# Where a one-column square root is computed: ScalarE (logarithm and exponential) or GpSimd (power)

## The chip, the cores and the metric

The kernel runs on the 8 cores of one Trainium2 chip, one sequence of the batch per core and no traffic between cores. The metric is the device time of the slowest core, in microseconds (us).

## The reference

One layer of an adaptive-normalisation transformer block over x of shape (8, 2048, 1024): a conditioning vector gives six modulation rows, a layer norm with shift and gain feeds a 16-head attention, and a ternary-weight linear layer on quantised activations follows. What matters here is the attention:

```python
scores = jnp.einsum('bhqd,bhkd->bhqk', q * scale, k * scale)
weights = jax.nn.softmax(scores.astype(jnp.float32), axis=-1)
out = jnp.einsum('bhqk,bhkd->bhqd', weights, v)
```

A softmax may subtract any number from the scores of a row without changing its result. The kernel subtracts a bound that is cheap to have: the product of the largest query norm of a block and the largest key norm of a head pair, which no score can exceed. That bound is the "guard" of this document. The norms come as squares, so a square root is needed: the guard is minus one eighth of the root of (largest squared query norm times largest squared key norm), one number that stands in all 128 partitions.

## The kernel before

It is written for the five engines by hand, each with its own program and explicit semaphores. Stages: modulation rows and layer norms (to about 150 us), projections of the first head pair, then the attention loop, then output projection, second norm and ternary layer.

The attention loop has 512 steps, s = 0 to 511: 8 head pairs p of 64 steps, each of 4 query blocks qb of 512 rows, each of two heads of 8 steps. TensorE runs it in groups of two steps (m), each group opened by a wait for the exponential of step 2m (`s_exp`). A group holds two score steps (L828 and L829, two matmuls side by side in the two halves of the array, into one of three PSUM pairs), the weights-times-values matmuls of earlier steps (L838), and a share of filler work: in every 8 steps, called an eight h here, one unit u = h of the projection of the next head pair's queries or keys (L858), the squared norms of the unit before (L868), in the first 16 eights also part of the value projection (L879), and in a few eights the broadcast of a modulation row (L893, L897).

ScalarE does one exponential per step (L440): 128x1024 scores from PSUM, scaled by 0.125 and with a column of `negB`, the guard, as its bias, written to one of seven `pr` buffers. Before the first step of each query block it waits until that block's guard is there (`s_nb`).

The guard of number e = 4p + qb is made in two parts. VectorE reduces the squared norms of a unit to one column (L639) and, if the unit was a block of queries, multiplies it by the key maximum into `gpr` (L573, `s_g`); it first waits until the root of the guard before has been read (`s_gs`). Then `guard_root` takes the root. Before the change it stands on ScalarE (L421 to L429): a logarithm into `gln`, a drain, an exponential with scale 0.5 into `gsq`, a drain, a copy with scale -0.125 into a column of `negB`. Guards 0 and 1 are made ahead of the loop. The other 30 are taken inside it at a place written out by hand: after step 8u + 14 for the first block of a head pair (due two steps later, at step 64p), after step 8u + 20 for the other three (due 4, 12 and 20 steps later).

GpSimd does little arithmetic: two memsets, and in the last stage a bias addition per tile (L347). Its queue issues DMAs in the attention loop, in a loop over h that follows the eights: the rows of the modulation matrix (`mod_load`, L317, each waiting for VectorE's sum of the row two before, `s_ma`), the next head pair's weights (`load_qk`, L293, at h = 3, 11, ...), and a few single loads.

Of the kernel before, what the change touches and what calls it, by code (L numbers as in the profile page):

```python
# [5 lines left out]
F32 = mybir.dt.float32  # L6
BF16 = mybir.dt.bfloat16
I32 = mybir.dt.int32
AF = mybir.ActivationFunctionType
ALU = mybir.AluOpType  # L10
# [14 lines left out]
def build_nc():  # L25
# [16 lines left out]
    def sb(name, shape, dt, kb):  # L42
        return nc.alloc_sbuf_tensor_at(name, shape, dt, offset=BASE + int(kb * KB)).ap()
# [51 lines left out]
    def small(name, shape, dt):  # L95
        n = int(np.prod(shape[1:])) * (2 if dt == BF16 else 4)
        t = sb(name, shape, dt, cur[0] / KB)
        cur[0] += -(-n // 32) * 32
        return t
# [9 lines left out]
    epsc = small("epsc", [128, 1], F32)  # L109
# [16 lines left out]
    nq = small("nq", [128, 2], F32)  # L126
    mk = small("mk", [128, 2], F32)
    gpr = small("gpr", [128, 1], F32)
    gln = small("gln", [128, 1], F32)
    gsq = small("gsq", [128, 1], F32)  # L130
    negB = small("negB", [128, 8], F32)
    gbr = small("gbr", [128, 8], F32)
# [11 lines left out]
    def bank2(a):  # L144
        return PS[:, a:a + 2, :].rearrange("p a b -> p (a b)")
# [18 lines left out]
    s_e, s_const, s_one, s_acc = sem("e"), sem("const"), sem("one"), sem("acc")  # L164
# [6 lines left out]
    s_sqr, s_np, s_nm, s_g, s_gs, s_nb = (sem("sqr"), sem("np"), sem("nm"), sem("g"),  # L171
                                          sem("gs"), sem("nb"))
# [14 lines left out]
    def unit(u):  # L187
        p, k = u // 8, u % 8
        if k < 2:
            return 0, p, k + 2  # L190
        if p == 7:
            return None
        return (1, p + 1, k - 2) if k < 6 else (0, p + 1, k - 6)
# [5 lines left out]

    PART = ((5, 18, 0), (2, 26, 1), (4, 36, 0), (3, 48, 0))  # L200
    PARTW = {w + kc: (n, kc, j) for n, (_, w, j) in enumerate(PART) for kc in range(8)}

    SPREAD = {32: (1, 0, 0), 33: (2, 0, 1), 34: (3, 0, 2), 35: (4, 1, 0), 36: (5, 1, 1),
# [5 lines left out]
    with nc.Block() as blk:  # L209
# [73 lines left out]
        @blk.gpsimd  # L283
        def _(g):
            g.dma_start(gcol[:, :], g_h.rearrange("o (k p) -> p (o k)", p=128),
                         allow_slow_non_contiguous=True).then_inc(d_gb, 16)
            g.dma_start(bcol[:, :], be_h.rearrange("o (k p) -> p (o k)", p=128),
                         allow_slow_non_contiguous=True).then_inc(d_gb, 16)
            g.dma_start(wsb[:, :], ws_h.partition_broadcast(128)).then_inc(d_ws, 16)

            def load_qk(p):
                for w, wh in enumerate((wq_h, wk_h)):
                    g.dma_start(wqk[:, p % 2, w, :, :],  # L293
                                wh[:, p * 128:(p + 1) * 128].rearrange("(k r) c -> r k c", r=128)
                                ).then_inc(d_qk[p % 2], 16)


            g.memset(vt0[:, :, :, 64:128], 1.0)
            g.wait_ge(s_acc, 10)
            load_qk(0)  # L300
            for i in range(8, NT):
                if i == 12:
                    g.wait_ge(s_acc, 16)
                g.dma_start(xt[i][:, :], x_h[i * 128:(i + 1) * 128, :]).then_inc(d_x[i], 16)
            g.dma_start(wv[:, :, :], wv_h[:, 0:512].rearrange("(k r) c -> r k c", r=128)
                        ).then_inc(d_v[0], 16)
            g.dma_start(wv2[:, :, :], wv_h[:, 512:1024].rearrange("(k r) c -> r k c", r=128)
                        ).then_inc(d_v[1], 16)
            g.wait_ge(s_y, 6)
            g.memset(vt1[:, :, :, 64:128], 1.0).then_inc(s_one, 1)  # L310
            g.wait_ge(s_y, 12)
            load_qk(1)

            def mod_load(part, kc, n):
                if n >= 2:
                    g.wait_ge(s_ma, n - 1)
                g.dma_start(wst2[:, n % 2, :],  # L317
                            wm_h[kc * 128:(kc + 1) * 128, part * D:(part + 1) * D]
                            ).then_inc(d_m[n % 2], 16)

            for h in range(58):
                if h == 32:

                    g.wait_ge(s_vl, 20)
                    g.dma_start(gbias[:, :], fb_h.partition_broadcast(128)).then_inc(d_fb, 16)
                if h == 34:
                    g.wait_ge(s_pv, 256)
                    for b in range(2):
                        g.dma_start(pk[:, b, :], pk_h[b * 128:(b + 1) * 128, :]).then_inc(d_pk, 16)
                if h + 2 in PARTW:  # L330
                    n, kc, _ = PARTW[h + 2]
                    mod_load(PART[n][0], kc, 8 * n + kc)
                if h % 8 == 3 and h < 48:

                    g.wait_ge(s_fp, h - 1)
                    load_qk(h // 8 + 2)

            g.wait_ge(s_fe, 58)
            for kc in range(8):
                if kc >= 4:  # L340
                    g.wait_ge(s_wo, kc - 3)
                g.dma_start(wos[:, kc % 4, :], wo_h[kc * 128:(kc + 1) * 128, :]
                            ).then_inc(d_wo[kc % 4], 16)

            for k in range(NT):
                g.wait_ge(s_h2, k + 1)
                g.tensor_tensor(x1[:, k % 7, :], x1[:, k % 7, :], gbias[:, :], ALU.add  # L347
                                ).then_inc(s_xg, 1)

        @blk.scalar  # L350
        def _(a):
# [30 lines left out]
            for it in range(10):  # L382
# [7 lines left out]
                if it >= 3 and it % 2 == 1:  # L390
                    b = (it - 3) // 2
                    c = slice(b * 512, (b + 1) * 512)
# [9 lines left out]
                if it < 8:  # L402
                    c = slice(2 * it, 2 * it + 2)
# [5 lines left out]
                    for i in (2 * it, 2 * it + 1):  # L409
                        if i >= 3:  # L410
                            a.wait_ge(d_t[i % 3], 16 * (i // 3))
                        a.activation(yr[:, i % 3, :], xt[i][:, :], AF.Identity,
                                     bias=nm2[:, i:i + 1], scale=r2[:, i:i + 1]).then_inc(s_y, 1)
# [4 lines left out]
                    for n in range(16, 20):  # L418
                        value_out(n)

            def guard_root(e):  # L421

                c = 4 * (e // 4 % 2) + e % 4
                a.wait_ge(s_g, e + 1)
                a.activation(gln[:, :], gpr[:, :], AF.Ln, bias=epsc[:, 0:1]).then_inc(s_gs, 1)
                a.drain()
                a.activation(gsq[:, :], gln[:, :], AF.Exp, scale=0.5)
                a.drain()
                a.activation(negB[:, c:c + 1], gsq[:, :], AF.Copy, scale=-0.125).then_inc(s_nb, 1)  # L429

            guard_root(0)
            guard_root(1)
            for s in range(NS):
                p, qb = s // 64, (s // 16) % 4
                if s % 16 == 0:
                    a.wait_ge(s_nb, s // 16 + 1)
                a.wait_ge(s_qk, s + 1)
                if s >= 7:
                    a.wait_ge(s_pv, s - 6)
                a.activation(pr[:, s % 7, :], bank2(2 * (s % 3)), AF.Exp,  # L440
                             bias=negB[:, 4 * (p % 2) + qb:4 * (p % 2) + qb + 1],
                             scale=0.125).then_inc(s_exp, 1)

                for lag in (14, 20):
                    u = (s - lag) // 8
                    if (s - lag) % 8 == 0 and u >= 0 and unit(u) is not None:
                        w, up, ub = unit(u)
                        if w == 0 and lag == (14 if ub == 0 else 20):
                            guard_root(4 * up + ub)
            for k in range(NT + 1):  # L450
                if k < NT:
                    a.wait_ge(s_x1, k + 1)
# [9 lines left out]
                if k >= 1:  # L462
                    i = k - 1
                    a.wait_ge(s_as, i + 1)
                    if i >= 2:
# [3 lines left out]
                                 bias=magc[:, 0:1], scale=asc[:, i:i + 1]).then_inc(s_z, 1)  # L469
                    a.wait_ge(s_z, i + 1)  # L470
                    a.activation(q8[:, i % 2, :], zr[:, i % 2, :], AF.Identity,
                                 bias=nmagc[:, 0:1]).then_inc(s_q, 1)

        @blk.vector
        def _(v):
            v.memset(epsc[:, :], EPS)
            v.memset(onec[:, :], 1.0)
            v.memset(magc[:, :], MAGIC)
            v.memset(nmagc[:, :], -MAGIC)
            v.memset(onesb[:, :], 1.0)  # L480
# [44 lines left out]
            for it in range(10):  # L525
# [9 lines left out]
                if it < 8:  # L535
                    c = slice(2 * it, 2 * it + 2)
# [85 lines left out]
            for h in range(64):  # L622
# [11 lines left out]
                u = h - 1  # L634
                if u >= 0 and unit(u) is not None:
                    w, up, ub = unit(u)
# [8 lines left out]
                if unit(h) is not None:  # L645
                    w, up, ub = unit(h)
# [21 lines left out]
                if h in SPREAD:  # L668
                    m, _, hf = SPREAD[h]
                    c = slice(512 * hf, 512 * hf + 512)  # L670
# [41 lines left out]
            for k in range(NT + 5):  # L712
# [14 lines left out]
                if k < NT:  # L727
                    c = slice(k, k + 1)
# [7 lines left out]
                if 1 <= k <= NT:  # L736
                    c = slice(k - 1, k)
# [5 lines left out]
                if k < NT:  # L743
                    c = slice(k, k + 1)
# [265 lines left out]
```

## Time and profile before

| | us |
|---|---|
| runs shown | 883.09 and 948.01, median 915.55 |
| the profiled execution | 883.55, span of its slowest core 881.8 |
| spans of its cores | 864.1 to 881.8 |
| attention loop on core 7, first to last exponential | 156.79 to 729.5 |
| ScalarE busy, VectorE busy, TensorE busy, GpSimd busy | 674.1, 598.2, 763.4, 92.5 |

The profile is that of core 7, the slowest. The loop is 65 % of the span, and TensorE and ScalarE are both near 97 % busy in most of it; which of them sets the pace in a stretch is seen from their waits and from the distance of like instructions in the timeline. TensorE's busy time counts a matmul until its modelled end, so that short waits behind it don't show as idle time; the distance between the starts of two groups shows them.

### The profile page before, as it was taken

The numbers are of one execution on the slowest core, as the hardware profiler recorded it, in microseconds if no ns is written. First come the engines' busy times: TensorE is split into PE (matmuls) and PEld (weight loads), VectorE is DVE, ScalarE is ACT, GpSimd is POOL, SyncE is SP. The second block draws the span as 40 slices with busy tenths as digits, with TensorE's granted clock in tenths as the row PEclk, the third lists the DMA queues.
The fourth block names the chain that finished last, engine by engine and source line by source line (L and its number), as shares of the span: only waits on it lengthen the run. The fifth ranks groups of instructions, "written<-read, shape, count | busy, mean of one in ns | idle before, by whom it ended". The sixth has DMA issues, their size and how long they took to land.

```text
span 881.8 us, 12421 instructions; the slowest of 8 cores (864.1 to 881.8 us)
## 1 busy us (share of the span) xinstructions
PE 763.4 (87%) x3552; PEld 268.0 (30%) x3552; DVE 598.2 (68%) x914; ACT 674.1 (76%) x820; POOL 92.5 (10%) x94
## 2 busy tenths in 40 slices
PE   0860899999999999999998999999999778879877
PEld 0320343333333332322323322232322223334332
DVE  6067743346665667776777877878786666788885
ACT  1015684789999999999998999999999992455442
POOL 2030100000010001001011001000000001322331
PEclk9975688889999999999999999999999998889999
DMA  7989354020040003323443124314212241345534
GB/s 212 306 224 187 49 72 73 7 34 10 13 87 7 11 18 72 91 67 81 84 153 61 31 84 88 90 36 103 74 44 94 66 139 41 91 147 176 151 88 167
DMA packets 85249, 79.98 MB, mean 91 GB/s; under 512 B 63296, under 2 KB 71488, under 8 KB 85184
## 3 DMA queue, kind: packets, MB, share of 16 engines
q1 hardware_dynamic: 59024, 46.16, 19.7%
q0 software_dynamic: 26160, 33.04, 16.4%
q8 instruction: 30, 0.49, 0.2%
q14 instruction: 35, 0.29, 0.1%
HBM read 60.31 MB, written 8.39 MB: 78 GB/s over the span
## 4 chain that ended last, share of the span: by engine, by line
PE 68%; DVE 12%; ACT 7%; issue 5%; DMA 5%; SPq 2%; DVEq 1%; ACTq 1%
PE PS L838 24%; PE PS L828 15%; PE PS L858 11%; PE PS L776 5%; ACT pr L440 4%; PE PS L972 3%; DMA wst<-wmod 3%; PE PS L868 2%; PE PS L764 2%; DVE x L718 2%; DVE hr L751 2%; DVE hr L748 2%; DMA x2T<-yr 2%; PE PS L879 2%; ACT jkb L455 2%
## 5 line engine op out<-in xcount | busy, mean ns | idle before, releaser
L440 ACT ACTIVATE pr<-PS,negB 128x1024 bf16<-128x1024 f32 x512 | 528.7, 1124 | 23.5 <-PE PS L829 22.3
L838 PE MATMUL PS<-pr,vt 128*128 128x512 bf16 x1024 | 258.9, 387 | 0.3 <-DVE nq L639 0.2
L838 PEld LDWEIGHTS PS<-pr,vt 128*128 128x128 bf16 x1024 | 87.7, 99 | 155.4 <-issue 83.8
L858 PE MATMUL PS<-x2T,wqk 128*128 128x512 bf16 x464 | 130.1, 383 | 0.6 <-DVE vt L627 0.6
L591 DVE RECIPROCAL rt<-rt 128x256 f32<-128x256 f32 x64 | 111.6, 1745 | 0.3
L584 DVE COPY ot<-PS 64x512 f32<-64x512 f32 x64 | 44.1, 689 | 99.5 <-PE PS L838 98.6
L828 PE MATMUL PS<-q_st,k_st 64*128 64x512 bf16 x256 | 77.9, 384 | 14.8 <-ACT pr L440 13.9
L828 PE MATMUL PS<-q_sw,k_sw 64*128 64x512 bf16 x256 | 77.4, 382 | 7.3 <-ACT pr L440 7.3
L829 PE MATMUL PS<-q_sw,k_sw 64*128 64x512 bf16 x256 | 78.3, 386 | 0.0
L829 PE MATMUL PS<-q_st,k_st 64*128 64x512 bf16 x256 | 77.6, 384 | 0.0
L972 PE MATMUL PS<-wtf,qT 128*128 128x512 bf16 x256 | 61.8, 399 | 16.9 <-DVE x L725 16.8
L956 PE MATMUL PS<-wop,attn 128*128 128x512 bf16 x256 | 61.0, 394 | 7.3 <-DVE x L718 7.2
L455 ACT ACTIVATE jkb<-x 128x1024 bf16<-128x1024 f32 x16 | 16.9, 1057 | 57.5 <-DVE x L718 57.5
L858 PEld LDWEIGHTS PS<-x2T,wqk 128*128 128x128 bf16 x464 | 40.4, 97 | 60.8 <-issue 28.4
L317 POOL DMA_DIRECT2D wst<-wmod x32 | 19.1, 599 | 363.5 <-DVE macc L607 205.9
L764 PE MATMUL PS<-wst,scb 128*128 128x512 f32 x64 | 33.9, 697 | 25.4 <-DMA wst<-wmod 25.4
L776 PE MATMUL PS<-wv,x2T 128*128 128x512 bf16 x192 | 52.0, 436 | 0.0
L347 POOL TENSOR_TENSOR x<-x,gbias 128x1024 f32<-128x1024 f32 x16 | 37.7, 2354 | 123.2 <-DVE hr L751 123.2
L585 DVE COPY rt<-PS 64x512 f32<-64x512 f32 x64 | 44.1, 689 | 0.9
L787 PE MATMUL PS<-x2T,wqk 128*128 128x512 bf16 x48 | 14.9, 475 | 34.4 <-DVE x2T L513 34.4
L972 PEld LDWEIGHTS PS<-wtf,qT 128*128 128x128 bf16 x256 | 25.3, 101 | 52.8 <-issue 27.5
L956 PEld LDWEIGHTS PS<-wop,attn 128*128 128x128 bf16 x256 | 25.5, 101 | 41.0 <-issue 13.7
(118 smaller groups left out, 773.5 us busy)
## 6 DMA issues: line engine op xcount, KB each, us to landing
wst<-wmod POOLq DMA_DIRECT2D x32, 512.0 KB, 3.9
wst<-wmod SPq DMA_DIRECT2D x16, 512.0 KB, 20.6
xr<-x SPq DMA_DIRECT2D x16, 512.0 KB, 3.4
out<-x SPq DMA_DIRECT2D x16, 512.0 KB, 3.4
xt<-x SPq DMA_DIRECT2D x8, 512.0 KB, 12.9
xt<-x POOLq DMA_DIRECT2D x8, 512.0 KB, 9.1
q_sw<-q_st SPq DMA_DIRECT2D x64, 64.0 KB, 2.0
wos<-wo POOLq DMA_DIRECT2D x8, 512.0 KB, 4.9
```

The lines of the kernel that those rows point to most:

```text
L440: a.activation(pr[:, s % 7, :], bank2(2 * (s % 3)), AF.Exp, bias=negB[:, 4 * (p % 2) + qb:4 * (p % 2) + qb + 1], scale=0.125).then_inc(s_e ...
L584: v.tensor_copy(ot[val, o, :], PS[val, 6, :])
L585: v.tensor_copy(rt[val, o, :], PS[den, 6, :]).then_inc(s_o, 1)
L591: v.reciprocal(rt[:, n % 2, c], rt[:, n % 2, c])
L764: ins = t.matmul(PS[:, 2 * (n // 8) + c, :], scb[:, n % 8, :], wst[n % 12][:, c * 512:(c + 1) * 512], start=(n % 8 == 0), stop=(n % 8 == 7))
L776: ins = t.matmul(PS[:, bank, :], x2T[:, k, i * 128:(i + 1) * 128], wvh[:, k, :], start=(k == 0), stop=(k == FC - 1))
L828: t.matmul(PS[:, b, :], ke, qe, start=True, stop=True)
L829: t.matmul(PS[:, b + 1, :], ko, qo, start=True, stop=True, tile_position=(64, 0)).then_inc(s_qk, 1)
L838: ins = t.matmul(PS[:, 6, :], vt[:, j + 8 * h, p % 4, m], pr[:, s % 7, c], start=(j == 0 and h == 0), stop=(j == 7 and h == 1))
L858: ins = t.matmul(PS[:, 7, :], wqk[:, up % 2, w, k, :], x2T[:, k, ub * 512:(ub + 1) * 512], start=(k == 0), stop=(k == 7))
L956: ins = t.matmul(PS[:, 2 * (k % 2) + c, :], attn[:, d, k * 128:(k + 1) * 128], wop[:, d, c * 512:(c + 1) * 512], start=(d == 0), stop=(d = ...
L972: ins = t.matmul(PS[:, 4 + 2 * (i % 2) + c, :], qT[:, i % 4, f, :], wtf[:, f, c * 512:(c + 1) * 512], start=(f == 0), stop=(f == FC - 1))
```

## The change

The root moves to GpSimd as a power with exponent one half, and the factor -0.125 goes with it. `halfc` is a column of 0.5, set once by VectorE at the start. The roots stand at the head of each turn of GpSimd's loop over h (one turn longer now), ahead of the DMA issues of that turn, for the unit of the turn before; guards 0 and 1 stand ahead of the loop. On ScalarE all of `guard_root` goes, with its places in the step loop. VectorE's `guard` and ScalarE's wait for `s_nb` stay as they are, so `s_gs` and `s_nb` now come from GpSimd.

```diff
-    gln = small("gln", [128, 1], F32)
+    halfc = small("halfc", [128, 1], F32)
@@ gpsimd
-            for h in range(58):
+            def guard_root(e):
+                c = 4 * (e // 4 % 2) + e % 4
+                g.wait_ge(s_g, e + 1)
+                if e > 0:
+                    g.wait_ge(s_nb, e)
+                g.tensor_tensor(gsq[:, :], gpr[:, :], halfc[:, :], ALU.pow).then_inc(s_gs, 1)
+                g.wait_ge(s_gs, e + 1)
+                g.tensor_scalar(negB[:, c:c + 1], gsq[:, :], -0.125, None, ALU.mult
+                                ).then_inc(s_nb, 1)
+
+            g.wait_ge(s_const, 1)
+            guard_root(0)
+            guard_root(1)
+            for h in range(59):
+                if h > 0 and unit(h - 1) is not None:
+                    w, up, ub = unit(h - 1)
+                    if w == 0:
+                        guard_root(4 * up + ub)
@@ scalar
-            def guard_root(e):
-                c = 4 * (e // 4 % 2) + e % 4
-                a.wait_ge(s_g, e + 1)
-                a.activation(gln[:, :], gpr[:, :], AF.Ln, bias=epsc[:, 0:1]).then_inc(s_gs, 1)
-                a.drain()
-                a.activation(gsq[:, :], gln[:, :], AF.Exp, scale=0.5)
-                a.drain()
-                a.activation(negB[:, c:c + 1], gsq[:, :], AF.Copy, scale=-0.125).then_inc(s_nb, 1)
-
-            guard_root(0)
-            guard_root(1)
...
-                for lag in (14, 20):
-                    u = (s - lag) // 8
-                    if (s - lag) % 8 == 0 and u >= 0 and unit(u) is not None:
-                        w, up, ub = unit(u)
-                        if w == 0 and lag == (14 if ub == 0 else 20):
-                            guard_root(4 * up + ub)
@@ vector
+            v.memset(halfc[:, :], 0.5)
```

## Rows read from the trace of the kernel before

**Rows 1.** A stretch, its length, busy PE, PEld, DVE, ACT, POOL; granted clock, DMA share, GB/s.
```profile
300.00:371.00 71.00, 69.08 (x355) 22.16 (x354) 48.29 (x65) 70.05 (x79) 3.96 (x6) 1.00 0.23 50
```
**Rows 2.** Who waited for whom, TensorE; us in total, times, longest.
```profile
PE PS L828 <- ACT pr L440: 21.2, 32, 1.4
```
**Rows 3.** Groups of instructions on ScalarE; count, then busy us and mean ns.
```profile
L425 ACT ACTIVATE gln<-gpr,epsc 128x1 f32<-128x1 f32 x32 | 9.6, 299 | 2.5 <-DVE gpr L573 2.5
L427 ACT ACTIVATE gsq<-gln 128x1 f32<-128x1 f32 x32 | 6.5, 203 | 2.6
L429 ACT ACTIVATE negB<-gsq 128x1 f32<-128x1 f32 x32 | 6.5, 203 | 2.4 <-issue 0.2
```
**Rows 4.** Timeline of ScalarE, third and fourth head pair; start us, length, runs merged.
```profile
340.36 0.34 ACT L425 ACTIVATE gln<-gpr,epsc 128x1 f32<-128x1 f32 x1
...
341.20 34.73 ACT L440 ACTIVATE pr<-PS,negB 128x1024 bf16<-128x1024 f32 x34
375.83 0.29 ACT L425 ACTIVATE gln<-gpr,epsc 128x1 f32<-128x1 f32 x1
...
376.61 14.25 ACT L440 ACTIVATE pr<-PS,negB 128x1024 bf16<-128x1024 f32 x14
...
408.36 0.34 ACT L425 ACTIVATE gln<-gpr,epsc 128x1 f32<-128x1 f32 x1
```
**Rows 5.** Timeline of TensorE behind a root: the first score matmul of four groups.
```profile
343.57 0.37 PE L828 MATMUL PS<-q_st,k_st 64*128 64x512 bf16 x1 [0.63 <-ACT pr L440]
...
345.51 0.39 PE L828 MATMUL PS<-q_st,k_st 64*128 64x512 bf16 x1
...
347.67 0.39 PE L828 MATMUL PS<-q_st,k_st 64*128 64x512 bf16 x1
...
349.80 0.39 PE L828 MATMUL PS<-q_st,k_st 64*128 64x512 bf16 x1
```
**Rows 6.** Timeline of ScalarE, first two head pairs; in brackets the wait before.
```profile
192.70 2.12 ACT L440 ACTIVATE pr<-PS,negB 128x1024 bf16<-128x1024 f32 x2 [0.72 <-PE PS L829]
...
220.43 6.40 ACT L440 ACTIVATE pr<-PS,negB 128x1024 bf16<-128x1024 f32 x6 [0.26 <-PE PS L829]
...
284.35 6.40 ACT L440 ACTIVATE pr<-PS,negB 128x1024 bf16<-128x1024 f32 x6 [0.26 <-PE PS L829]
...
293.38 6.40 ACT L440 ACTIVATE pr<-PS,negB 128x1024 bf16<-128x1024 f32 x6 [0.26 <-PE PS L829]
```
**Rows 7.** Timeline of ScalarE, fifth head pair, behind two roots.
```profile
460.48 5.31 ACT L440 ACTIVATE pr<-PS,negB 128x1024 bf16<-128x1024 f32 x5
466.49 3.27 ACT L440 ACTIVATE pr<-PS,negB 128x1024 bf16<-128x1024 f32 x3 [0.70 <-PE PS L829]
...
472.46 4.13 ACT L440 ACTIVATE pr<-PS,negB 128x1024 bf16<-128x1024 f32 x4 [0.91 <-PE PS L829]
```
**Rows 8.** Timeline of TensorE in the same eight: what its norm matmul waited for.
```profile
460.16 0.38 PE L868 MATMUL PS<-sq,onesb 128*128 128x512 bf16 x1 [0.88 <-DVE rt L585]
```
**Rows 9.** Timeline of VectorE: the product for a first block of a head pair.
```profile
374.65 0.16 DVE L573 TENSOR_TENSOR gpr<-nq,mk 128x1 f32<-128x1 f32 x1 [0.16 <-issue]
```
**Rows 10.** Groups of instructions on GpSimd: longest, and smallest, of the trace.
```profile
L298 POOL MEMSET vt<- 128x4096 bf16 x1 | 3.5, 3531 | 0.0
...
L26 POOL MEMSET const-float32-1.0<- 128x1 f32 x1 | 0.1, 98 | 0.0
```
**Rows 11.** The line L347 of GpSimd: ns min/median/max, first and last start.
```profile
L347 POOL TENSOR_TENSOR x<-x,gbias x16: 2342/2356/2368, 744.9 to 864.0; 128x1024 f32<-128x1024 f32 x16
```
**Rows 12.** Timeline of VectorE, fifth head pair: a product.
```profile
461.49 0.16 DVE L573 TENSOR_TENSOR gpr<-nq,mk 128x1 f32<-128x1 f32 x1 [0.16 <-issue]
```
**Rows 13.** Timeline of GpSimd around it: two issues of modulation rows.
```profile
456.19 0.70 POOL L317 DMA_DIRECT2D wst<-wmod  x1 [5.95 <-DVE macc L607]
467.12 0.57 POOL L317 DMA_DIRECT2D wst<-wmod  x1 [10.24 <-DVE macc L607]
```
**Rows 14.** The page: DMA issues by line, KB each, median us from issue to landing.
```profile
wst<-wmod POOLq DMA_DIRECT2D x32, 512.0 KB, 3.9
```

## The prediction

> **What bounds the kernel now.** I read the busy time by stretch first. In a 71 us stretch in the middle of the attention loop ScalarE is busy 70.05 us and TensorE 69.08 us, at a granted clock of 1.00, that is 2.4 GHz [rows 1]. The reader is to see that two engines are full and that the shares don't say which one leads. The waits say more: over the span TensorE waited 21.2 us in 32 places for an exponential before a score matmul [rows 2]. That is a ceiling of a kind, for ScalarE's roots can't be the cause of more than that in the places that show; but TensorE's busy time runs to modelled ends, so I don't build the sum on it. I build it on the distance of like instructions in the timelines.
>
> In the third and fourth head pair two roots of the same block stand at 340.36 and 408.36 us [rows 4]: 68.00 us for 64 steps, with four roots in them. Between them lies a run without a root, 34 exponentials from 341.20 to 375.83 [rows 4], 34.63 us or 1.0185 us a step. At that pace 64 steps take 65.19 us. So four roots cost this head pair 68.00 - 65.19 = 2.81 us, 0.70 each. The run without a root shows what would be late next. TensorE's groups behind a root begin at 343.57 (0.63 us late, on an exponential), 345.51, 347.67 and 349.80 [rows 5]; the last three follow at 1.94, 2.16 and 2.13 us with no wait, and a fourth group like the first of these makes 8.17 us for eight steps, against 8 x 1.0185 = 8.15. So with the roots away TensorE's own work is the bound, a hair above ScalarE.
>
> **The change part by part.** *Removed from ScalarE*: 32 roots of three activations, 0.299 + 0.203 + 0.203 us [rows 3]. With the drains between them a root takes 375.83 to 376.61 or 340.36 to 341.20 [rows 4], 0.78 to 0.84 us. What is saved is not that, but how far the root pushes TensorE, so I go through the 30 roots inside the loop.
> - Roots 2 and 3 (first head pair): ScalarE soon waits 0.72 us for scores again [rows 6], and TensorE leads. 0.
> - Roots 4 to 7 (up to 293.38): 64 exponentials from 220.43 to 293.38 [rows 6] take 72.95 us. TensorE's pace with the value projection among its work is 284.35 to 293.38 [rows 6], 9.03 us an eight, 72.24 for eight. Together 0.7.
> - Root 8, where the value projection has just ended: partly covered. I take 0.5.
> - Roots 9 to 16: the case above, 8 x 0.70 = 5.6.
> - Roots 17 and 18 (fifth head pair): behind them ScalarE does 5 steps, or fewer, and then waits 0.70 and 0.91 us for TensorE [rows 7], whose norm matmul had waited 0.88 us for VectorE's copy [rows 8]. VectorE carries the modulation sums there and leads. 0.
> - Roots 19 to 28: 10 x 0.70 = 7.0. Roots 29 to 31: 3 x 0.70 = 2.1.
>
> Sum: 0.7 + 0.5 + 5.6 + 7.0 + 2.1 = 15.9 us. The roots 0 and 1 ahead of the loop I count at nothing: TensorE leads in the eights that follow them, as behind roots 2 and 3.
>
> *Added on GpSimd*: 32 powers and 32 multiplications on one column, and two waits for its own results in each root. The trace shows no power. From below, the smallest operation on that engine took 0.098 us [rows 10]; from above, a two-operand operation on 1024 columns took 2.36 us [rows 11], and the longest instruction of all 3.53 us [rows 10]. A column is nearest in size to the first, so I take 0.3 us for the power and 0.1 for the multiplication, and 0.1 us for each of the three hand-overs: 0.7 us for the chain from product to guard. Its room: the product of a first block ended at 374.65 + 0.16 = 374.81 [rows 9]. Its guard is due at the second step behind the root's old place: the steps there begin at 376.61 and one step later at 377.63, which is 376.85 without the root's 0.78. Room 2.04 us; the chain fits with 1.3 to spare. This holds at seven places, the first blocks of head pairs 1 to 7. In the other blocks the old place is six steps later and the guard due four steps behind it, so that at least ten steps of 1.02 us lie between product and use. VectorE's next product, which waits for the power before it (`s_gs`), follows a whole eight later, 8 us, except between products 0 and 1: there 0.3 us of power stands where ScalarE's logarithm took 0.299 [rows 3].
>
> *Moved in queues*: the roots now stand in GpSimd's order between DMA issues, and behind a waiting root stand the modulation rows and the weights of the next head pair. In the fifth head pair an issue went out at 456.19, the product fell at 461.49 [rows 12], and the next issue came at 467.12 [rows 13], when VectorE's sum released its buffer; so a root fits into idle time of the queue, and the issue behind it loses nothing. Only the first two modulation rows and the weights had run ahead, and they now go out up to two eights later. The rows land 3.9 us after issue [rows 14] and are summed two eights (16 us) behind their turn; the weights are used seven eights behind. I count this at nothing; without that cover an issue that came late by one eight would stall VectorE's sum by the 3.9 us of its landing, once a part of the modulation, four times, 16 us. `halfc` is one memset while the first loads are under way: nothing.
>
> A rule of the Trainium skill speaks against the change. The page "GPSIMD Engine Reference", section "Instruction dispatch", has it that the first call of a freshly loaded kernel of that engine pays about 6 us for fetching its code, with no instruction in the profile. Here the 16 additions of L347, the first of that kind in the program, took 2342 to 2368 ns [rows 11], so the first one paid nothing that shows in its length. If the power paid it once, the sum would be 15.9 less an estimated 5 at the first guard, 872.7; what it would do if paid more often is the fourth case below.
>
> The sum goes against the profiled execution: 883.55 - 15.9 = 867.6 us. That execution agrees with the lower of the two runs shown (883.09); taken from their median of 915.55 the same gain would read 899.6.
>
> **The rivals.** *Full price*: every root in the loop returns its whole 0.80 us because TensorE catches up wherever it seems to lead: 30 x 0.80 = 24.0, 859.5 us. For it: waits shorter than a matmul's modelled end don't show. Against it: groups at 1.94 to 2.16 us without a wait [rows 5], and the waits for VectorE [rows 8].
>
> *A slow power*: it costs what the 1024-column operation costs, 2.36 us [rows 11]. The chain is 2.36 + 0.1 + 0.3 = 2.76, 0.72 over its room at seven places, 5.0 us. 867.6 + 5.0 = 872.6 us. For it: a power is many steps of arithmetic, an addition is one. Against it: it has one column, not 1024.
>
> *One start-up* of the power's code, at the first guard alone, as long as GpSimd's longest instruction, 3.53 us [rows 10]: the first exponential and VectorE's second product wait for it, 867.6 + 3.5 = 871.1 us. Nothing in the rows shows one; the rule quoted above would make it longer.
>
> *Slower than before*: both instructions of a root cost what GpSimd's longest instruction costs, 3.53 us [rows 10], because a power runs as a long routine whose code has to come in again behind every DMA issue of that engine. The chain is 7.36 us, 5.32 over its room, and at seven places ScalarE, and behind it TensorE, stands still for 37.2 us in sum. 867.6 + 37.2 = 904.8 us. It decides from a chain of 2.04 + 15.9 / 7 = 4.3 us on; slower by over 2 % it is from 6.8 on. For it: the queue issues DMAs between the roots, and a root is followed by other code each time. Against it: L347 shows no such cost [rows 11], nor does the one-column memset of 0.098 us [rows 10].
>
> *The change doesn't do what it says*: the roots leave ScalarE, but GpSimd's queue is held by an issue ahead of the root, so that the guard is late. Rows 12 and 13 speak against it (the queue was idle 5 us ahead of the product); it would cost what the slow power costs.
>
> **How the numbers follow.** Forecast 0.62, full price 0.14, slow power or held queue 0.10, one start-up 0.06, slower than before 0.08. The likeliest case gives 867.6 us; alone it lies between 863 and 872, as root 8, roots 17 and 18 (up to 1.4) and the last stages with their changing clock go one way or the other. The range over all cases is 859 to 899: it begins at the full price, holds the cases at 871 and 873, and ends short of 904.8, where the gain taken from the median would also lie. A measurement of this kernel can tell about 2 % from no change, which is 17.7 us. Full price is beyond it and of the forecast about a sixth (0.11): faster 0.25. Slower is the fourth case, 0.08. The rest, 0.67, is within 2 %.
>
> **What would show it.** In the profile after: no one-column activation between exponentials; runs of 64 exponentials in 65.2 us in the third, fourth and seventh head pair; TensorE without a wait for an exponential but in the last eights, where it has less to do; one power of 0.2 to 0.5 us on GpSimd in 32 places, and the exponential of step 64p following the one before it in 1.0 us. The prediction is wrong if that exponential waits for GpSimd at the seven first blocks, if eights with the projection and nothing more among TensorE's work become longer than 8.17 us, or if the first two head pairs gain more than 1 us.

## The result and the profile after

The changed kernel takes 861.05 us (median), the kernel before 881.85 us in runs beside it. The ratio is 0.9843, its 95 % interval 0.9775 to 0.991: between 0.9 and 2.3 % faster; whether by more than 2 % stays open. Some executions of either kernel are in a slower state, at a lower granted clock on some cores: the ratio is taken without them and the two medians with them, so it isn't their quotient. Applied to the profiled execution of before (883.55 us) that is 13.9 us, where the prediction had 15.9. The profiled execution after took 858.91 us. The 24.6 us between the two profiled executions are too many. In that of before the slowest core, core 7, began the loop at 156.8 us (148.0 after), with a granted clock of 0.81 from 100 to 157 us (after: 0.97 from 92 to 148), and its clock was 0.91 from 157 to 237 us, so that its first head pair took 79.9 us (74.0 to 74.1 on cores 0 to 5). Core 0 went from a span of 865.2 to 854.1 us.

The gain lies in the attention loop. From the start of the first exponential to the end of the last it took 566.9 us before (median of cores 0 to 5) and 554.8 after. What follows the loop took 150.7 to 152.2 us before and 150.6 to 152.9 after.

The first view is the busy time of a stretch of the same stage as [rows 1], with its columns:

```profile
285.00:356.00 71.00, 70.61 (x362) 22.34 (x360) 49.41 (x67) 69.94 (x69) 9.31 (x17) 1.00 0.28 66
```

TensorE went from 69.08 to 70.61 of 71 us, at the same granted clock of 1.00. ScalarE stays at 70, with 69 instructions in place of 79, because the exponentials fill what the roots left. The waits of TensorE, to set against [rows 2]:

```profile
PE PS L828 <- ACT pr L446: 8.8, 11, 1.4
PE PS L868 <- DVE rt L585: 7.2, 9, 1.7
```

The 32 waits for an exponential, 21.2 us, became 11 waits, 8.8 us. All but one of these (0.2 us) come after 660 us, in the last eights of the loop, where TensorE has less to do. From 150 to 667 us, that is up to the start of eight 57, the kernel before has these:

```profile
PE PS L828 <- ACT pr L440: 10.0, 18, 0.9
```

The changed kernel has none up to the start of its eight 57 (643 us). The timeline of ScalarE shows the same from its side, to set against [rows 4]:

```profile
296.11 28.75 ACT L446 ACTIVATE pr<-PS,negB 128x1024 bf16<-128x1024 f32 x28 [0.26 <-PE PS L829]
325.02 106.51 ACT L446 ACTIVATE pr<-PS,negB 128x1024 bf16<-128x1024 f32 x104 [0.16 <-PE PS L829]
431.89 4.13 ACT L446 ACTIVATE pr<-PS,negB 128x1024 bf16<-128x1024 f32 x4 [0.36 <-PE PS L829]
436.72 4.27 ACT L446 ACTIVATE pr<-PS,negB 128x1024 bf16<-128x1024 f32 x4 [0.70 <-PE PS L829]
```

The reader is to see one unbroken run of 104 exponentials, 1.02 us each, where four roots stood in every 64 steps. Behind it, in the fifth head pair, ScalarE waits for TensorE as it did in [rows 7]: VectorE leads there.

On GpSimd the groups of the two new lines (count, busy us, mean ns, idle before):

```profile
L327 POOL TENSOR_TENSOR gsq<-gpr,halfc 128x1 f32<-128x1 f32 x32 | 18.2, 569 | 313.2 <-DVE gpr L573 313.1
L329 POOL TENSOR_SCALAR negB<-gsq 128x1 f32<-128x1 f32 x32 | 9.4, 292 | 5.2 <-POOL gsq L327 5.2
```

A power takes 0.57 us, a multiplication 0.29, and in 31 of the 32 places GpSimd waits for the product, not the other way round. The timeline of the three engines at the first block of the fourth head pair (the place that answers to [rows 9]):

```profile
357.50 0.16 DVE L573 TENSOR_TENSOR gpr<-nq,mk 128x1 f32<-128x1 f32 x1 [0.16 <-issue]
...
358.40 0.42 DVE L651 TENSOR_TENSOR sq<-q_st 128x512 bf16<-128x512 bf16 x1
...
357.87 0.57 POOL L327 TENSOR_TENSOR gsq<-gpr,halfc 128x1 f32<-128x1 f32 x1 [3.43 <-DVE gpr L573]
358.61 0.32 POOL L329 TENSOR_SCALAR negB<-gsq 128x1 f32<-128x1 f32 x1 [0.16 <-POOL gsq L327]
...
354.51 11.49 ACT L446 ACTIVATE pr<-PS,negB 128x1024 bf16<-128x1024 f32 x11
```

The product ends at 357.66 and the guard at 358.93, so the chain is 1.27 us (1.25 on core 0). ScalarE's eleven exponentials run past it without a gap. On core 0 the exponential that needs the guard began 2.1 us behind the product, so 0.86 us lie between guard and exponential; 0.2 of them are needed for the hand-over (e3 below), which leaves some 0.65 to spare.

**By eights.** For the reading below I take the start of every eighth exponential from the trace of each core. The distances are the eights 0 to 63, the last one up to the start of the last exponential; one head pair is eight of them. A root stands in eights 2 and 3, and then in eights 7, 9, 10, 11, 15, 17 and so on, four in a head pair; the eight behind a first-block root (8, 16, 24, ...) belongs with it, since before it was shorter than the others. The median over cores 0 to 5, in us:

| eights | roots in them | before | after | gained | predicted |
|---|---|---|---|---|---|
| 0 to 6 | 2, 3 | 64.50 | 64.25 | 0.25 | 0 |
| 7 to 16 | 4 to 8 | 90.63 | 89.95 | 0.7 | 1.2 |
| 17 to 32 | 9 to 16 | 135.98 | 131.49 | 4.5 | 5.6 |
| 33 to 40 | 17 to 20 | 75.63 | 73.93 | 1.7 | 1.4 |
| 41 to 48 | 21 to 24 | 70.26 | 68.50 | 1.8 | 2.8 |
| 49 to 56 | 25 to 28 | 68.08 | 66.86 | 1.2 | 2.8 |
| 57 to 63 | 29 to 31 | 60.61 | 58.49 | 2.1 | 2.1 |
| sum | | 565.7 | 553.5 | 12.2 | 15.9 |

So the shape is that of the prediction, and 3.7 us are missing, most of them in eights 17 to 32 and 41 to 56.

The first row hides two things. Eights 2 and 3, where roots 2 and 3 stood, gained 0.6 us. Eight 0 lost 0.34, but only because the first exponential now begins 1.28 us behind the first product in place of 1.62; eight 1 begins 11.33 us behind it in both kernels.

### The profile page after: what moved, and what is told of

Read it like the earlier page. It is cut to its first block, busy times and chain, and to the rows that moved or that the text cites. A ratio compares the mean times of both kernels' runs of the same rounds, so it can differ in the third digit from the quotient of the medians.

```text
span 857.1 us, 12390 instructions; the slowest of 8 cores (850.5 to 857.1 us)
## 1 busy us (share of the span) xinstructions
PE 753.0 (88%) x3552; PEld 265.3 (31%) x3552; DVE 598.2 (70%) x915; ACT 657.1 (77%) x724; POOL 120.9 (14%) x158
## 4 chain that ended last, share of the span: by engine, by line
PE 72%; DVE 11%; DMA 6%; issue 4%; ACT 4%; DVEq 2%; SPq 1%; ACTq 1%; POOL 0%; POOLq 0%
PE PS L838 25%; PE PS L828 15%; PE PS L858 11%; PE PS L972 7%; PE PS L956 4%; DMA x2T<-yr 3%; PE PS L868 3%; PE PS L764 2%; DMA wst<-wmod 2%; PE PS L879 2%; ACT pr L446 1%; DMA xt<-x 1%; DVE xt L530 1%; DVE x2T L513 1%; DVE x L718 1%
## 5 line engine op out<-in xcount | busy, mean ns | idle before, releaser
L838 PE MATMUL PS<-pr,vt 128*128 128x512 bf16 x1024 | 256.3, 383 | 0.4 <-DVE nq L639 0.4
L972 PE MATMUL PS<-wtf,qT 128*128 128x512 bf16 x256 | 68.8, 433 | 7.2 <-DVE x L725 7.2
L956 PE MATMUL PS<-wop,attn 128*128 128x512 bf16 x256 | 65.1, 414 | 9.0 <-DVE x L718 8.9
L327 POOL TENSOR_TENSOR gsq<-gpr,halfc 128x1 f32<-128x1 f32 x32 | 18.2, 569 | 313.2 <-DVE gpr L573 313.1
L787 PE MATMUL PS<-x2T,wqk 128*128 128x512 bf16 x48 | 14.5, 464 | 40.8 <-DVE x2T L513 40.8
L764 PE MATMUL PS<-wst,scb 128*128 128x512 f32 x64 | 29.8, 629 | 22.9 <-DMA wst<-wmod 22.9
L776 PE MATMUL PS<-wv,x2T 128*128 128x512 bf16 x192 | 42.9, 379 | 0.0
L972 PEld LDWEIGHTS PS<-wtf,qT 128*128 128x128 bf16 x256 | 27.5, 108 | 46.6 <-issue 41.5
```

The lines of the kernel that those rows point to most:

```text
L764: ins = t.matmul(PS[:, 2 * (n // 8) + c, :], scb[:, n % 8, :], wst[n % 12][:, c * 512:(c + 1) * 512], start=(n % 8 == 0), stop=(n % 8 == 7))
L776: ins = t.matmul(PS[:, bank, :], x2T[:, k, i * 128:(i + 1) * 128], wvh[:, k, :], start=(k == 0), stop=(k == FC - 1))
L838: ins = t.matmul(PS[:, 6, :], vt[:, j + 8 * h, p % 4, m], pr[:, s % 7, c], start=(j == 0 and h == 0), stop=(j == 7 and h == 1))
L956: ins = t.matmul(PS[:, 2 * (k % 2) + c, :], attn[:, d, k * 128:(k + 1) * 128], wop[:, d, c * 512:(c + 1) * 512], start=(d == 0), stop=(d = ...
L972: ins = t.matmul(PS[:, 4 + 2 * (i % 2) + c, :], qT[:, i % 4, f, :], wtf[:, f, c * 512:(c + 1) * 512], start=(f == 0), stop=(f == FC - 1))
```

## The experiments

All edits are against the changed kernel unless said otherwise. A loop time is the median over the cores of one profiled execution, from the start of the first exponential to the end of the last (554.8 after). Ratios are against the kernel before, measured on the same chip.

**e1: the roots' time put back on ScalarE.** The guard stays on GpSimd; ScalarE does three one-column activations with the same drains at the old 30 places in the loop, on other data. Nobody waits for them.

```diff
+                for lag in (14, 20):
...
+                            a.activation(gd[:, 0:1], onec[:, :], AF.Ln, bias=epsc[:, 0:1])
+                            a.drain()
+                            a.activation(gd[:, 1:2], gd[:, 0:1], AF.Exp, scale=0.5)
+                            a.drain()
+                            a.activation(gd[:, 2:3], gd[:, 1:2], AF.Copy, scale=-0.125)
```

> The changed kernel, with the three one-column activations and two drains of a root put back on ScalarE at the 30 old places, on constants, with results that nobody reads; the guard still comes from GpSimd. Theory, that what was saved is ScalarE's time on TensorE's path: the attention loop of an undisturbed core goes from 554 us (after) back to 566 to 568 us, as before, with the eights that had roots at 8.8 us again, and the time is that of the kernel before within 0.5 %. Rival, that what was saved is the earlier arrival of the guard and VectorE's wait for the root before: the loop stays at 554 to 556 us.

Measured: 871.66 us, ratio 0.9985 (0.9947 to 1.0023), loop 567.3. The groups on ScalarE, then the waits of TensorE, over the span and from 150 to 655 us (the start of eight 57):

```profile
L456 ACT ACTIVATE gd<-onec,epsc 128x1 f32<-128x1 f32 x30 | 8.9, 296 | 0.0
```

```profile
PE PS L840 <- ACT pr L447: 19.3, 30, 1.4
...
PE PS L840 <- ACT pr L447: 9.7, 18, 0.7
```

The 18 waits are back, and the whole gain is gone. They stand behind roots 9 to 16, 19 to 25, 27 and 28; roots 2 to 8, 17 and 18 cause none that shows, and the other 12 waits are those of the last eights. What the change gives is ScalarE's time alone; that the guard is made elsewhere, and when, gives nothing that shows.

**e2: no root and no factor at all.** GpSimd's part is taken out and the exponential's bias is a column of zeros; this kernel leaves the root of the guard and its factor out of the computation.

```diff
-            def guard_root(e):
...
-                if s % 16 == 0:
-                    a.wait_ge(s_nb, s // 16 + 1)
...
+            v.memset(negB[:, :], 0.0)
...
-                    v.wait_ge(s_gs, 4 * p + qb)
+                    v.wait_ge(s_g, 4 * p + qb)
```

> Leaves out the root and the factor: GpSimd has no guard work, ScalarE waits for none, and the bias column is zero (a softmax doesn't depend on it); VectorE still forms the product. Theory, that GpSimd's chain of 1.25 us lies wholly inside its room of about 2.1 us: the loop stays within 0.5 us of the 554 us of after. Rival, that the guard's arrival at the first block of a head pair or GpSimd's traffic costs something: the loop is 1 us or more shorter, and the step 64p follows the one before it in 1.00 us where after has 1.09.

Measured: 857.64 us, ratio 0.9852 (0.9805 to 0.99), loop 555.5. TensorE's waits:

```profile
PE PS L808 <- ACT pr L426: 9.0, 11, 1.4
```

The same 11 waits, and eights 7 to 40 within 0.2 us of the changed kernel's. The loop isn't shorter but 0.7 us longer; 0.4 of that is its first exponential, which waits for no guard and begins 0.87 us behind the first product, while eight 1 begins where it did (11.33). The exponentials of the steps 64p follow those before them in 1.00 to 1.36 us in both kernels, so what lies over 1.0 there isn't the guard either. GpSimd's chain costs nothing: all of it is hidden.

**e3 and e5: the chain made longer.** Three more powers in each root (e3), and one more (e5), each with its wait; the exponent is 1, so the value stays.

```diff
                 g.tensor_tensor(gsq[:, :], gpr[:, :], halfc[:, :], ALU.pow).then_inc(s_gs, 1)
                 g.wait_ge(s_gs, e + 1)
+                for j in range(3):
+                    g.tensor_tensor(gsq[:, :], gsq[:, :], onec[:, :], ALU.pow).then_inc(s_px, 1)
+                    g.wait_ge(s_px, 3 * e + j + 1)
```

> Three more powers with exponent one, each waiting for the one before, in every root on GpSimd. The chain from product to guard goes from 1.25 us to 1.25 + 3 x 0.73 = 3.4 us, 1.3 us over the room of 2.1 us at the seven first blocks. Theory: the exponentials of steps 64p come 1.3 us late each and the loop grows by 7 to 10 us; the other blocks lose nothing. Rival, that TensorE paces the loop with so much work in hand that a late exponential is made up: the loop grows by 0 to 3 us.

> One more power with exponent one in every root on GpSimd: the chain goes from 1.25 us to about 1.98 us, just inside the room of 2.1 us. Theory: the seven eights with a first block's guard stay within 0.1 us of after (9.03, 8.25, 8.25, 8.17, 8.16, 8.33 us) and the loop within 1 us of after's 554.9. Rival, that the cost of the four powers came from GpSimd's traffic or its queue and not from lateness at the first blocks: each of those eights is longer by a third of what the four powers added, about 0.5 us, and the loop by 4 to 6 us.

Measured, e3: 885.92 us, ratio 1.0129 (1.005 to 1.0208), loop 572.4. e5: 865.1 us (one run), loop 558.7. The eights with a first-block root, in us, median of the cores:

| eight | 7 | 15 | 23 | 31 | 39 | 47 | 55 | 44 (another root's) |
|---|---|---|---|---|---|---|---|---|
| after | 9.03 | 9.03 | 8.25 | 8.25 | 8.17 | 8.17 | 8.33 | 9.30 |
| e5 | 9.03 | 9.03 | 8.40 | 8.32 | 8.31 | 8.31 | 8.50 | 12.90 |
| e3 | 10.53 | 10.54 | 10.03 | 10.03 | 10.03 | 10.58 | 10.03 | 16.71 |

With one more power the chain from product to guard is 1.97 us at six of the seven places (2.15 at the last), and the exponential begins 0.2 us behind the guard. That is 2.17 us behind the product, where the changed kernel's began after 2.4 at the first two places and after 2.02 to 2.12 at the next four: a hair outside. Those eights grow by 0 to 0.17 us, which the next eight gives back (8.10 in place of 8.24). With three more the chain is 3.69 us, and each of the seven grows by 1.5 to 2.4 us. The waits of ScalarE in e3 (the longest is that of the loop's first exponential), then the timelines of GpSimd and ScalarE at one of the places, core 0:

```profile
ACT pr L449 <- POOL negB L332: 15.0, 6, 5.8
```

```profile
373.47 1.94 POOL L330 TENSOR_TENSOR gsq<-gsq,onec 128x1 f32<-128x1 f32 x3 [0.43 <-POOL gsq L327]
375.57 0.37 POOL L332 TENSOR_SCALAR negB<-gsq 128x1 f32<-128x1 f32 x1 [0.17 <-POOL gsq L330]
...
376.15 2.12 ACT L449 ACTIVATE pr<-PS,negB 128x1024 bf16<-128x1024 f32 x2 [1.76 <-POOL negB L332]
```

The guard ends at 375.94, and ScalarE, idle for 1.76 us, begins the exponential 0.2 later. So the room of some 2 us is real, with the hand-over to ScalarE inside it. What neither theory had is eight 44: 3.6 us longer in e5 and 7.4 in e3, at a root with ten steps of room. With it e3's loop grew by 17.6 us in place of the 7 to 10 expected, and e5's by 3.9 in place of 1. The next part is about that.

**e8: the order of GpSimd's queue.** VectorE's longest wait in eight 44 of e3, core 0:

```profile
DVE enc L699 <- DMA wtf<-tern: 6.4, 1, 6.4
```

and the landings of the transposes of the ternary weights in the same kernel (us from issue: smallest, median, largest):

```profile
DMA to landing us min/median/max: 3.0/4.3/13.8
```

One transpose took 13.8 us to land, and VectorE, whose next unpacking writes the buffer that it reads, stood still for 6.4. What is new around it is the load of the next head pair's weights, two issues of GpSimd in turn 43. Before, they had run ahead in the queue; now they stand behind root 23. Issues and transpose on core 0, before:

```profile
526.98 0.89 POOL L293 DMA_DIRECT2D wqk<-wq  x1 [0.61 <-issue]
527.86 0.90 POOL L293 DMA_DIRECT2D wqk<-wk  x1
533.81 0.98 POOL L317 DMA_DIRECT2D wst<-wmod  x1 [5.05 <-DVE macc L607]
...
534.74 1.24 SPq L257 DMA_TRANSPOSE wtf<-tern  x1
```

The same timeline after:

```profile
524.13 0.97 POOL L293 DMA_DIRECT2D wqk<-wq  x1 [0.83 <-issue]
525.10 0.90 POOL L293 DMA_DIRECT2D wqk<-wk  x1
526.55 0.98 POOL L317 DMA_DIRECT2D wst<-wmod  x1 [0.56 <-DVE macc L607]
...
527.48 1.38 SPq L257 DMA_TRANSPOSE wtf<-tern  x1
```

VectorE's wait for it, after:

```profile
DVE enc L696 <- DMA wtf<-tern: 0.3, 1, 0.3
```

and the timeline in e5, core 4, its slowest:

```profile
526.60 0.97 POOL L293 DMA_DIRECT2D wqk<-wq  x1 [0.91 <-issue]
527.57 1.17 POOL L293 DMA_DIRECT2D wqk<-wk  x1
528.74 0.62 POOL L317 DMA_DIRECT2D wst<-wmod  x1
...
529.31 1.25 SPq L257 DMA_TRANSPOSE wtf<-tern  x1
...
538.91 0.69 DVE L698 TENSOR_SCALAR enc<-pk 128x1024 int32<-128x1024 int32 x1 [2.15 <-DMA wtf<-tern]
...
542.11 0.59 PE L870 MATMUL PS<-sq,onesb 128*128 128x512 bf16 x1 [3.20 <-DVE rt L587]
```

The last line is TensorE: behind VectorE's wait its norm matmul waited 3.20 us for VectorE. In e3, core 0, the weights go out at 545.96 and the transpose at 547.49. So the weights led the transpose by 7.8 us before, by 3.4 after, by 2.7 in e5 and by 1.5 in e3, and the longest landing of a transpose on these cores was 5.8, 7.6, 9.5 and 13.8 us. Over all cores the transpose behind the weights landed in 4.8 to 5.5 us before, 5.8 to 7.6 after, 6.6 to 9.7 in e5 and 11.1 to 14.5 in e3; eight 44 took 9.30 us (core 1, which lost nothing) to 14.34 in e5. The weights aren't alone: a modulation row of 512 KB (`wst`) goes out beside the transpose, at 526.55 after, at 528.74 in e5 and at 547.89 in e3. In e4 below, which loads that row later, the transpose at the same lead of 3.4 us landed in 3.7 to 5.5 us. e8 is e5 with the weights issued one turn earlier, ahead of root 23 and its two powers:

```diff
+                if h % 8 == 2 and h < 48:
+                    g.wait_ge(s_fp, h)
+                    load_qk(h // 8 + 2)
...
-                if h % 8 == 3 and h < 48:
-                    g.wait_ge(s_fp, h - 1)
-                    load_qk(h // 8 + 2)
```

> The kernel with two powers in a root once more, but the weights of the next head pair are issued ahead of the root of their turn of GpSimd's loop instead of one root behind it. Theory, that its eight 44 of 12.9 us (after: 9.3) came from the weights, which a later root pushed into the ternary transpose that VectorE waits for: the transposes land within 6 us, VectorE doesn't wait for one, eight 44 is 9.3 us again and the loop within 1 us of 554.9. Rival, that the second power itself held VectorE or TensorE in that eight: it stays at 12 us or more and the loop at 558.

Measured: 858.93 us (one run), loop 554.9, eight 44 back at 9.30 on every core. The slowest core's landings:

```profile
DMA to landing us min/median/max: 3.0/3.9/5.0
```

The extra power is still there, and the 3.8 us of the loop are gone. It was the order in the queue: what then ran beside the transpose was the weights and the row together.

**e4, e6 and e9: where the missing microseconds went.** In eights 48 to 50 stand roots 25 and 26 of before, yet the three took 25.75 us before and 25.80 after. TensorE's waits in eight 50 of the changed kernel:

```profile
PE PS L868 <- DVE rt L585: 1.3, 1, 1.3
```

Its norm matmul waits for VectorE, on which unpacking (turns 42 to 49), the last part of the modulation sums (turns 48 to 55) and the spreads (44, 45) fall together there. e4 lets that part begin two turns later:

```diff
-    PART = ((5, 18, 0), (2, 26, 1), (4, 36, 0), (3, 48, 0))
+    PART = ((5, 18, 0), (2, 26, 1), (4, 36, 0), (3, 50, 0))
...
-              44: (6, 0, 0), 45: (7, 0, 1), 56: (8, 0, 0), 57: (9, 0, 1)}
+              44: (6, 0, 0), 45: (7, 0, 1), 58: (8, 0, 0), 59: (9, 0, 1)}
...
```

> The sums of the last modulation part stand in the eights 50 to 57 (after: 48 to 55) and their two broadcasts in 58 and 59 (after: 56 and 57), so that the unpacking of the ternary weights (42 to 49) no longer falls into the same eights. Theory, that VectorE sets the end of the eights 48 to 50 since ScalarE's roots are gone: those three go from 25.8 us to 24.6 to 24.9 us, and the loop is 0.5 to 1.5 us shorter. Rival, that TensorE's own order or a late load sets them: they stay at 25.8 us.

Measured: 857.16 us, ratio 0.9826 (0.9791 to 0.986), loop 552.9; eights 48 to 50 take 24.6 us. In the changed kernel VectorE waited for no load in these eights, only for TensorE, so it wasn't a late row. The 1.2 us that roots 25 and 26 did not return are VectorE's.

e6 is e4 with four of the unpackings moved to turns 58 to 61 and the rest to 46 to 49:

```diff
+    TERN = {46: 0, 47: 1, 48: 2, 49: 3, 58: 4, 59: 5, 60: 6, 61: 7}
...
-                i = h - 42
-                if 0 <= i < 8:
+                i = TERN.get(h, -1)
+                if i >= 0:
```

> The sums of the last modulation part in the eights 50 to 57 and their broadcasts in 58 and 59, as one experiment before; and the eight ternary unpackings in 46 to 49 and 58 to 61 (after: 42 to 49), so that from eight 42 on no two of these jobs of VectorE share an eight except the last two broadcasts. Theory, that VectorE sets the end of the eights 43 to 45 as well: those three go from 26.6 us (after) to 25.6 or less, the eights 48 to 50 to 24.6, the loop to 551 to 552.5 us, and the time to 0.3 to 0.6 % below after. Rival, that the broadcasts alone (TensorE's filler waits for VectorE's copy of the broadcast) set the eights 43 to 45: they stay at 26.4 to 26.8 us and the loop at 553.

Measured: 857.6 us, ratio 0.9822 (0.9769 to 0.9874), loop 552.8, short of the 551 to 552.5 expected. Eights 43 to 45 fall from 26.6 to 25.4 us, so VectorE was the limit there too; late transposes weren't, for in e9 below eight 44 stays at 9.29 without any. But eight 60 grows to 10.03, as VectorE meets the unpacking again there, and the sum is that of e4.

e9 is e4 with e8's earlier weights.

> The changed kernel with both repairs: the weights of the next head pair issued ahead of the root, and the sums of the last modulation part two eights later. Theory: loop 552 to 553 us as with the later sums alone, no transpose over 6 us, no wait of VectorE for one on any core, time 1.6 to 2.0 % below the kernel before. Rival, that the earlier weights collide with the modulation rows instead: the eights 42 to 45 grow by 0.5 us or more.

Measured: 857.96 us, ratio 0.9822 (0.9792 to 0.9853), loop 553.1. No transpose landed later than 4.9 us from its issue; the time is e4's. In the changed kernel itself the late weights cost 0.3 us at the most (eight 44 on core 0, 9.64), too little to show.

**e7: the changed kernel again**, beside e6.

> The changed kernel once more, on the same chip as the two others of this call. Both theories: 1.3 to 1.7 % below the kernel before, loop 553 to 557 us; it is the measure for the runs beside it.

Measured: 859.06 us, ratio 0.9836 (0.9789 to 0.9884), loop 554.8. The four versions e4, e6, e7 and e9 have intervals that overlap: e4's loop is 2 us shorter than the changed kernel's, eight by eight, but as a time that can't be told apart.

Roots on VectorE in place of GpSimd, and a root as one fused instruction on GpSimd, weren't tried.

## Why the prediction came out as it did

**What bounds the loop.** Right: ScalarE led by its roots' time, and without them TensorE leads. e1 gives the time back with the guard left on GpSimd, and e2 shows that the new chain adds nothing to it.

**The base.** The forecast of 867.6 lies 6.5 us above the measured 861.05 although its gain was too large by 2 us. The sum went against an execution of 883.55; the runs of before beside e1 to e4 have a median of 872.73. The likeliest case was given 863 to 872 us, and the measured time lies below that; from 872.73 the same sum would come to 856.8, under the whole range. That 861.05 lies inside the range of 859 to 899 owes something to the slow start and first head pair of the execution that the sum went against. The gain is the quantity to judge: 15.9 predicted, 13.9 by the ratio (8 to 20 by its interval), 12.2 by the loop's eights.

**Roots 2 and 3, 0.** Measured 0.6 (eights 2 and 3). The text read one wait of ScalarE, 0.72 us, as TensorE's lead through all of the first head pair.

**Roots 9 to 16, 5.6.** Measured 4.5. TensorE's pace was right: most eights are 8.16 us, against 8.15 and 8.17 in the text. But the sum took 1.0185 us a step, and in the fourth head pair three eights of eight (the first, the third and the last) take 8.24 or 8.25, so that 64 steps last 65.53 us and not 65.19. Before, they lasted 67.99, so a root there cost 0.61 and not 0.70. Why those three are longer the runs don't tell.

**Roots 4 to 8, 1.2.** Measured 0.7. The eights behind a first-block root (8.46 and 8.24 before, 9.03 and 8.67 after) had already won back part of it, which the sum didn't look at.

**Roots 19 to 28, 7.0.** The term that was mis-sized most. Eights 33 to 56 gained 4.7. The text carried the third head pair's 0.70 into the sixth and seventh, but there VectorE sets some of the ends, as the text itself had it in the fifth: e4 and e6 got 1.2 us back in eights 48 to 50 and another 1.2 in eights 43 to 45. The question that was asked of roots 17 and 18, who leads in this eight, was not asked of 23, 25 and 26. Roots 17 and 18 at nothing, and 29 to 31 at 2.1, came out (2.1).

**The chain on GpSimd.** The price was too low by half. Its 0.7 us held three hand-overs, the last one to ScalarE, so it stands against 1.25 us to the guard and 0.2 to the exponential, 1.45: the power took 0.57 in place of 0.3, the multiplication 0.29 in place of 0.1, a hand-over 0.16 to 0.21 in place of 0.1. The room was right, 2.04 against 2.02 to 2.12 measured at four places and more at the others, and that decided: counted to the exponential, 1.45 costs nothing there, 2.17 (e5) up to 0.17 us, and 3.89 (e3) 1.5 us or more a place.

**The queue moves, "I count this at nothing".** True of the changed kernel to 0.3 us, but for a reason that wasn't given. The text asked when the moved weights are used; it didn't ask what else is on its way when they go out. Their late issue slows the transposes, and through them VectorE: 3.6 us in e5, 7.4 in e3, and nothing again in e8. At a lead of 3.4 us the changed kernel pays 0.3 us on one core; with 0.7 us less of it e5 pays 0 to 5.0 us by core, 3.6 in the median.

**The first call.** The rule of the Trainium skill quoted ahead, on the fetch of a fresh kernel's code, doesn't show here. The timeline of GpSimd at the first two guards:

```profile
146.92 0.57 POOL L327 TENSOR_TENSOR gsq<-gpr,halfc 128x1 f32<-128x1 f32 x1 [25.73 <-DVE gpr L573]
147.67 0.23 POOL L329 TENSOR_SCALAR negB<-gsq 128x1 f32<-128x1 f32 x1 [0.18 <-POOL gsq L327]
148.04 0.57 POOL L327 TENSOR_TENSOR gsq<-gpr,halfc 128x1 f32<-128x1 f32 x1
```

The first power is as long as the second, and it began 0.15 us behind the product (146.61 + 0.16). So there are no 6 us between the product and the end of the first power; whether a power is such a fresh kernel the runs don't tell.

**The rivals.** Full price (24 us) falls with the eights: VectorE and TensorE keep what ScalarE returns. The held queue falls with the groups of GpSimd above: it stood idle for 313.1 us until the products came. The slow power and the start-up fall with 0.57 us. The slower case had its shape right: e3, at a chain of 3.9 us as the text counts it, has a loop 5.5 us longer than before's, earlier than the 4.3 from which it was to decide; it left out the queue's 7.4 us, and the gain to be eaten up was 12 us and not 15.9. The 1.3 % by which e3's time is longer are too many: on core 0 of its profiled execution the granted clock was 0.91 from 150 to 235 us (1.00 on core 2).

**What was to show it.** The waits of TensorE and the missing roots came as said. The head pairs took 66.0, 65.5 and 66.9 us (third, fourth, seventh) for the 65.2 named. The power lies above its 0.2 to 0.5. Of the three signs against the prediction the first, a wait for GpSimd at the first blocks, didn't come; the other two did, by little. Eights of the fourth head pair take 8.24 and 8.25 us, over the 8.17, and the first two head pairs gained 1.3 us, over the 1; eight 16 gives 0.43 of it back.

## What to carry to other kernels

An operation taken off a full engine returns the distance to whatever ends next, and that has to be asked eight by eight: the same root gave 0.6 us where TensorE led and nothing where VectorE did. A chain moved to an idle engine costs nothing as long as it fits between producer and use, so measure that room first; here it forgave a price that was off by a factor of two. And when a wait enters a queue that also issues transfers, look at what those transfers will now run beside, not only at when their data is needed.

## What was not expected of the hardware

A multiplication of one column on GpSimd took 0.22 to 0.23 us in all 32 places of e5, mostly beside a reciprocal of VectorE, and up to 1.44 us beside other work of VectorE in e3. The timelines of both engines in e3, core 0:

```profile
544.45 1.18 DVE L610 SCALAR_TENSOR_TENSOR macc<-wst,sc,macc 128x1024 f32<-128x1024 f32 x1
545.55 0.69 DVE L699 TENSOR_SCALAR enc<-pk 128x1024 int32<-128x1024 int32 x1
...
544.83 1.44 POOL L332 TENSOR_SCALAR negB<-gsq 128x1 f32<-128x1 f32 x1 [0.16 <-POOL gsq L330]
```

It begins inside VectorE's sum and ends at 546.27, when the unpacking behind that sum ends (546.24). Beside the square of 0.42 us (358.40 to 358.82 in the fourth head pair above) it takes 0.32 and ends 0.11 behind the square. This agrees with the Trainium skill, page "SBUF — State Buffer", section "Who interferes with whom": a VectorE instruction with two SBUF inputs contends with a GpSimd instruction that reads SBUF, over ports that are an exclusive lock. For the unpacking, which has one input, the row shows the same end. The powers of the changed kernel, 566 to 575 ns throughout, don't show it; of the added powers of e5 (core 4) the 27 that begin during a square took 0.65 or 0.66 us, the other five 0.55.

A transpose by DMA landed in 3.0 to 5.8 us before, and in 5.8 to 7.6, 6.6 to 9.7 and 11.1 to 14.5 us with 512 KB of weights issued 3.4, 2.7 and 1.5 us ahead of it and a row of 512 KB within 1 us of it; with the weights 3.4 us ahead and no such row (e4) it landed in 3.7 to 5.5 us.
